# Convolution over sorted edges: groups of seven edge tiles in place of four, source one-hots by fourteen, and one report of TensorE per group

**Trace summary.** How to read it: one execution, slowest core, us unless ns; L and a number is a source line. 1 busy time by engine, 2 the same in 40 slices (tenths; PEclk the granted TensorE clock), 3 DMA queues, 4 the chain that set the end, 5 groups by cost and what they waited for, 6 DMA issues and landing times. The chain is left out here.

```text
span 2564.7 us, 47112 instructions
## 1 busy us (share of the span) xinstructions
PE 2197.1 (86%) x12457; PEld 1817.1 (71%) x12458; DVE 1442.4 (56%) x4035; ACT 834.4 (33%) x2320; POOL 1616.3 (63%) x2085
## 2 busy tenths in 40 slices
PE   6967777778877766578799999999989999995998
PEld 5745656656655544458599999867769999994898
DVE  9865444535544544457622223289977888886111
ACT  2512222222222211116233333345544444441333
POOL 4767777777777777770165555387757777760333
PEclk9988988888789976865799999999989999996999
DMA  5243333333333333333133343332221111111222
GB/s 169 85 111 103 100 101 101 99 102 102 101 102 101 101 103 101 100 102 119 46 125 109 113 142 109 100 112 87 88 74 41 49 45 47 49 43 60 36 37 30
DMA packets 139023, 227.28 MB, mean 89 GB/s; under 512 B 26923, under 2 KB 99456, under 8 KB 138946
## 3 DMA queue, kind: packets, MB, share of 16 engines
q0 software_dynamic: 56240, 142.70, 20.3%
q1 hardware_dynamic: 81186, 82.10, 9.6%
q10 hardware_dynamic: 1520, 1.58, 0.2%
HBM read 174.97 MB, written 51.30 MB: 88 GB/s over the span
## 5 line engine op out<-in xcount | busy, mean ns | idle before, releaser
L945 POOL DMA_INDIRECT all_XN<-h_table,l_srcI x782 | 776.0, 992 | 243.8 <-issue 229.7
L1152 PE MATMUL gcn_acc<-all_XN,gcn_hot 128*128 128x256 f32 x796 | 253.5, 474 | 131.8 <-DMA all_XN<-h_table,l_srcI 113.6
L1152 PE MATMUL gcn_acc<-all_XN 128*128 128x256 f32 x768 | 242.6, 471 | 120.3 <-DMA all_XN<-h_table,l_srcI 98.1
L1152 PEld LDWEIGHTS gcn_acc<-all_XN,gcn_hot 128*128 128x128 f32 x796 | 177.3, 233 | 191.4 <-issue 106.1
L1152 PEld LDWEIGHTS gcn_acc<-all_XN 128*128 128x128 f32 x768 | 167.9, 229 | 175.0 <-issue 91.5
L1858 ACT ACTIVATE moe_hidden<-moe_hid_ps,moe_b 128x128 f32<-128x128 f32 x420 | 131.1, 363 | 277.4 <-PE moe_hid_ps L1939 277.4
L1045 DVE COPY_PREDICATED gcn_last_seen<-gcn_seen_sb,gcn_seen 128x392 f32<-128x392 int32 x98 | 57.6, 588 | 277.2 <-ACT gcn_seen_sb L879 277.1
L879 ACT COPY gcn_seen_sb<-gcn_seen 128x392 f32<-128x392 f32 x98 | 47.5, 485 | 500.9 <-PE gcn_seen L1159 499.6
L1939 PEld LDWEIGHTS moe_hid_ps<-moe_xst,held_held 128*128 128x128 f32 x1680 | 202.9, 192 | 10.3 <-issue 5.7
L1939 PE MATMUL moe_hid_ps<-moe_xst,held_held 128*128 128x128 f32 x1680 | 206.0, 276 | 0.6 <-DVE moe_xst L1879 0.6
L1946 PE MATMUL moe_y_ps<-held_held,moe_hidden 128*128 128x256 f32 x840 | 199.0, 380 | 0.5 <-DVE moe_y L1910 0.5
(11 more groups left out here) (440 smaller groups left out, 4599.4 us busy)
## 6 DMA issues: line engine op xcount, KB each, us to landing
held_held<-in_e_w SPq DMA_DIRECT2D x32, 512.0 KB, 4.7
slots_out<-moe_y SPq DMA_DIRECT2D x105, 128.0 KB
all_XN<-h_table,l_srcI POOLq DMA_INDIRECT x782, 2.8
all_X<-in_x SPq DMA_DIRECT2D x7, 896.0 KB, 11.2
rows_table<-all_XN SPq DMA_DIRECT2D x7, 896.0 KB, 4.2
z_table<-held_held SPq DMA_DIRECT2D x49, 128.0 KB
x_table<-all_XN SPq DMA_DIRECT2D x49, 128.0 KB, 1.7
out<-all_X SPq DMA_DIRECT2D x49, 128.0 KB, 1.7
```

The lines of the kernel that those rows point to most:

```text
L945: nc.gpsimd.indirect_dma_start(msg[b][:, c, :], None, self.h_table, bass.IndirectOffsetOnAxis(self.srcI[:, GE * g + c:GE * g + c + 1], 0)) ...
L1152: last = nc.tensor.matmul(acc[b % NA][:, :], hot[b % NH][:, c, :], msg[b][:, c, :], start=(c == 0), stop=(c == n - 1))
```

**Old kernel.**

- time, median of 3 runs: 2569.66 us (2567.38 to 2570.68)
- the profiled execution's own time: 2566.44 us
- its span: 2564.7 us
- PE (TensorE) busy: 2197.1 us, 86%
- POOL (GpSimd) busy: 1616.3 us, 63%
- DVE (VectorE) busy: 1442.4 us, 56%
- ACT (ScalarE) busy: 834.4 us, 33%
- first gather issued at: 138.20 us
- last gather issued at: 1151.13 us
- granted TensorE clock, 300 to 500 us: 0.87
- the same, 1000 to 1100 us: 0.77
- the same, 1160 to 1240 us (the stage behind): 0.50

**Computes.**

```python
dst = jnp.minimum((6250 * jax.random.uniform(key, (100000,)) ** 2.0).astype(jnp.int32), 99999)
_o = jnp.argsort(dst, stable=True)
src, dst = src[_o], dst[_o]
...
# layer 0, edge_index = (src, dst)
h = x @ W
norm = deg_inv_sqrt[src] * deg_inv_sqrt[dst]
out = jax.ops.segment_sum(h[src] * norm[:, None], dst, num_segments=N)
...
# layer 1, where the roles are swapped: dst, src = edge_index
agg = jnp.zeros_like(x).at[dst].set(x[src])
```

**Patch.** A group has seven edge tiles (112 groups), the message ring has four groups of seven in place of eight of four, and GpSimd may be three groups of seven ahead. The source one-hots cover fourteen edge tiles (56 times), the products for the last edges come per group of seven and ahead of the group's sum, and one semaphore report of TensorE per group stands for both. VectorE adds a group up two turns after its one-hot. An attention tile lies in every group, for 24 of 28 rounds of four groups. The last group has 782 - 7 x 111 = 5 edge tiles; before it had 2.

```diff
-GE = 4
+GE = 7
+BT = 2 * GE
...
-            self.iota_8 = s.sb("iota_8", [P, P, 8], BF16)
+            self.iota_14 = s.sb("iota_14", [P, P, BT], BF16)
...
-        GP = G // 2
+        GP = G
...
-                    by_group = dst_rows[:, :].rearrange("p (c e) -> p c e", c=2)
                     for k, op in enumerate((ALU.min, ALU.max)):
-                        nc.vector.tensor_reduce(reach[:, k, :], by_group, AX_X, op).then_inc(reach_ready, 1)
+                        nc.vector.tensor_reduce(reach[:, k, :], dst_rows[:, :], AX_X, op).then_inc(reach_ready, 1)
...
-        NB = 8
-        NG = 4
-        NH = 8
+        NB = 4
+        NH = 4
         NA = 4
-        NS = 4
+        NS = 2
         NP = 2
-        LAG = 4
-        PT = 2 * GE
-        PAIRS = G // 2
+        LAG = 2
+        BLOCKS = G // 2
+        Q = G // NB
...
-            SLOTS = (0, 1, 2, 4, 5, 6)
-            NK = len(SLOTS)
-            KQ = (T - 1) // NK
+            KQ = (T - 1) // NB
             CHUNKED = 2
             ATT = CHUNKED + KQ
             PLAIN = ATT + KQ
-            assert KQ * NK == T - 1 and NK % 2 == 0 and PLAIN < G // NB and NC + 2 < CHUNKED * NB
+            assert KQ * NB == T - 1 and PLAIN < Q - 1 and NC <= 2 * (CHUNKED * NB - 1) and Q * NB == G
...
                     def place(h, k):
                         after(act, src_hot, 2 * h + 2)
-                        after(act, seen_ready, h - NS + 1)
-                        nc.scalar.activation(hi_hot[k % NS][:, :, :], hi_eq[k % 2][:, :, :], ACT.Copy, scale=self.spot).then_inc(hi_ready, 1)
-
-                    def keep_seen(h, k):
-                        after(act, seen_ready, h + 1)
-                        after(act, lasts_kept, 2 * (h - 1))
-                        nc.scalar.copy(seen_sb[k % 2][:, :].bitcast(F32), seen[k % NP][:, :]).then_inc(seen_copied, 1)
-
-                    def next_tiles(h, k):
-                        after(act, lasts_kept, 2 * h + 2)
-                        nc.scalar.activation(tile_no[k % 2][:, :], tile_no[k % 2][:, :], ACT.Identity, bias=steps[:, 1:2]).then_inc(tile_no_ready, 1)
+                        after(act, summed, 2 * (h - NS + 1))
+                        nc.scalar.activation(hi_hot[k][:, :, :], hi_eq[k][:, :, :], ACT.Copy, scale=self.spot).then_inc(hi_ready, 1)
+
+                    def keep_seen(g, k):
+                        if isinstance(g, int) and g >= G - LAG:
+                            act.wait_ge(ends_seen, g - (G - LAG) + 1)
+                        else:
+                            after(act, summed, g + 1)
+                        after(act, lasts_kept, 2 * (g - 1))
+                        nc.scalar.copy(seen_sb[k][:, :].bitcast(F32), seen[k][:, :]).then_inc(seen_copied, 1)
+
+                    def next_tiles(g, k):
+                        after(act, lasts_kept, 2 * g + 2)
+                        nc.scalar.activation(tile_no[k][:, :], tile_no[k][:, :], ACT.Identity, bias=steps[:, 1:2]).then_inc(tile_no_ready, 1)
...
+                    def step(q, b):
+                        g = NB * q + b
+                        if not isinstance(q, int) or g >= 4:
+                            next_tiles(g - 4, b % 2)
+                        if b % 2 == 0 and (not isinstance(q, int) or g < G):
+                            place(NB // 2 * q + b // 2, b // 2)
+                        if not isinstance(q, int) or g >= 2:
+                            keep_seen(g - 2, b % 2)
+
+                    for g in range(CHUNKED * NB):
+                        step(g // NB, g % NB)
...
                     for g in range(G):
                         b = g % NB
-                        after(pool, summed, g - NG + 1)
+                        after(pool, summed, g - NB + 1)
                         for c in range(edge_tiles(g)):
                             nc.gpsimd.indirect_dma_start(msg[b][:, c, :], None, self.h_table,
                                                          bass.IndirectOffsetOnAxis(self.srcI[:, GE * g + c:GE * g + c + 1], 0)).then_inc(msg_in[b], 16)
...
-                        after(dve, seen_ready, h - NS + 1)
-                        nc.vector.tensor_tensor(lo_hot[k % NS][:, :, :], self.src_lo[:, ds(PT * h, PT)].unsqueeze(1).broadcast_to([P, P, PT]),
-                                                self.iota_8[:, :, :], ALU.is_equal).then_inc(src_hot, 1)
+                        after(dve, summed, 2 * (h - NS + 1))
+                        nc.vector.tensor_tensor(lo_hot[k][:, :, :], self.src_lo[:, ds(BT * h, BT)].unsqueeze(1).broadcast_to([P, P, BT]),
+                                                self.iota_14[:, :, :], ALU.is_equal).then_inc(src_hot, 1)
                         after(dve, hi_ready, h - 1)
-                        nc.vector.tensor_tensor(hi_eq[k % 2][:, :, :], self.src_hi[:, ds(PT * h, PT)].unsqueeze(1).broadcast_to([P, T, PT]),
-                                                self.iota_8[:, 0:T, :], ALU.is_equal).then_inc(src_hot, 1)
+                        nc.vector.tensor_tensor(hi_eq[k][:, :, :], self.src_hi[:, ds(BT * h, BT)].unsqueeze(1).broadcast_to([P, T, BT]),
+                                                self.iota_14[:, 0:T, :], ALU.is_equal).then_inc(src_hot, 1)
 
                     def targets(g, b, q):
...
                     def last_edges(g, b, q):
-                        if b % 2 == 1:
-                            return
-                        h, k = NB // 2 * q + b // 2, b // 2
-                        after(dve, seen_copied, h + 1)
-                        after_alone(dve, self.passed, lasts_kept, 2 * h)
-                        nc.vector.copy_predicated(last_seen[:, :], seen_sb[k % 2][:, :], seen[k % NP][:, :]).then_inc(lasts_kept, 1)
-                        after_alone(dve, self.passed, tile_no_ready, h)
-                        nc.vector.copy_predicated(last_tile[:, :], seen_sb[k % 2][:, :], tile_no[k % 2][:, :]).then_inc(lasts_kept, 1)
+                        k = b % 2
+                        after(dve, seen_copied, g + 1)
+                        after_alone(dve, self.passed, lasts_kept, 2 * g)
+                        nc.vector.copy_predicated(last_seen[:, :], seen_sb[k][:, :], seen[k][:, :]).then_inc(lasts_kept, 1)
+                        after_alone(dve, self.passed, tile_no_ready, g)
+                        nc.vector.copy_predicated(last_tile[:, :], seen_sb[k][:, :], tile_no[k][:, :]).then_inc(lasts_kept, 1)
...
-                    def see(h, k):
+                    def see(g, b, q):
+                        h, k, i = NB // 2 * q + b // 2, b // 2, b % 2
                         after(pe, hi_ready, h + 1)
-                        after(pe, lasts_kept, 2 * (h - NP + 1))
-                        for c in range(PT):
-                            last = nc.tensor.matmul(seen[k % NP][:, c * T:(c + 1) * T], lo_hot[k % NS][:, :, c], hi_hot[k % NS][:, :, c], start=True, stop=True)
-                        last.then_inc(seen_ready, 1)
-
-                    def groups(q, n):
-                        for b in range(n):
-                            sum_up(NB * q + b, b, q)
-                            if b % 2 == 1:
-                                see(NB // 2 * q + b // 2, b // 2)
...
+                            n = NB * (q - CHUNKED) + b + 2
+                            keys_and_values(n, b % 2, P)
+                            see(NB * q + b, b, q)
                             sum_up(NB * q + b, b, q)
-                            if b % 2 == 1:
-                                see(NB // 2 * q + b // 2, b // 2)
-                            if b in SLOTS:
-                                context(n, P)
+                            context(n, P)
...
                     with pe.Fori(ATT, PLAIN) as q:
                         for b in range(NB):
+                            see(NB * q + b, b, q)
                             sum_up(NB * q + b, b, q)
-                            if b % 2 == 1:
-                                see(NB // 2 * q + b // 2, b // 2)
-                            if b in SLOTS:
-                                j = SLOTS.index(b)
-                                attention(NK * (q - ATT) + j + 2, (j + 1) % 2)
-                    with pe.Fori(PLAIN, G // NB) as q:
-                        groups(q, NB)
+                            attention(NB * (q - ATT) + b + 2, (b + 1) % 2)
+                    for g in range(NB * PLAIN, G - LAG):
+                        see(g, g % NB, g // NB)
+                        sum_up(g, g % NB, g // NB)
                     n_groups = wide_count(pe)
-                    for h in range(G // NB * NB // 2, PAIRS):
-                        see(h, h % NS)
-                    for g in range(G // NB * NB, G):
+                    for g in range(G - LAG, G):
+                        see(g, g % NB, g // NB)
+                    for g in range(G - LAG, G):
                         sum_up(g, g % NB, g // NB)
```

(114 more changed lines are left out.)

8 lines of the change are left out of this document (4 added, 4 removed).

**Outcome.** Run time went up by 0.9%.

| | before | after |
|---|---|---|
| time, median | 2567.5 us (10 runs, 2563.3 to 2570.7) | 2590.1 us (8 runs, 2583.1 to 2595.3) |
| ratio | | 1.009, 95% interval 1.0077 to 1.0102 |
| span of the profiled execution | 2564.7 us | 2589.9 us |
| first gather issued at | 138.20 us | 143.15 us |
| last gather issued at | 1151.13 us | 1174.76 us |

What follows compares the result with a forecast made beforehand. GpSimd's queue of 782 gathers was taken to bound the kernel where the change acts. Longer gathers +10 us and a longer end +2 us, nothing saved on the path, sum to +12 us: 2580 us, range 2563 to 2592.

Steps and rivals of the forecast that it cites:

- What bounds the stage: Gather stage: GpSimd's queue of 782 gathers at 1.29 us, about 1,010 us, sets its length; savings on VectorE buy nothing.
- What makes a gather longer: Gather stage: GpSimd waits until the running VectorE operation ends; the 782 transfers lose about 35 us so before the change.
- The size of that term: Gathers: sum of (length less 0.12 us) squared grows from about 140 to 199, by 1.4; 35 us become 49.
- The discount from 14 to 10 us: Longer gathers: +14 us at most, +10 us taken as the likeliest.
- Where that rule ends: Gathers: chance and length of a wait both grow with one VectorE operation's length, so loss follows the sum of squares.
- The start: Ahead of the first gather: the prediction names no change there and adds nothing for it.
- The tail: End of the gather stage: last group has 5 edge tiles instead of 2; three more on PE add about 2 us.
- The other side: Gathers: each VectorE operation costs GpSimd a fixed time; fewer return 10 us, kernel takes 2560 us; chance of faster 0.16.
- A gain from a higher granted clock of TensorE: Gate behind the gather stage: a higher TensorE clock would also make the kernel faster; no size or own chance given.

**Why the prediction was right in direction and too small in size.**

The prediction added 10 us for longer gathers, 2 us for a longer end and nothing for the start, 12 us in all. The kernel took 22.6 us longer (2590.1 in place of 2567.5 us). Between the two profiled executions it was 18.6 us of longer gathers, 1.5 us at the end and 4.9 us at the start. The main cause is that GpSimd's gathers are held up by VectorE operations with both inputs in SBUF, and the change made the one-hots among these longer: one gather takes 1016 ns in place of 992.

**What bounds the stage: right.** The prediction said that GpSimd's chain of 782 gathers sets the length of the stage, and that the 71 us taken from VectorE, the fewer adds and the fewer reports buy nothing. The gathers kept their idle time (243.8 us before, 244.9 after) and GpSimd waited for no buffer.

**What makes a gather longer: right, and the main cause.** The prediction read from two gathers that GpSimd waits at a gather's start until the running VectorE operation ends. After the change one gather takes 1016 ns in place of 992, 18.6 us in all over 782 gathers, because VectorE's one-hots are longer: the lane one-hot of the sources 1.09 us in place of 0.69, the target one-hot 1.09 in place of 0.69. Two runs show it from both sides. With nothing changed but the target one-hots of two groups of four built by one operation (1.22 us), the kernel before went from 2566.2 to 2586.6 us, and its gathers from 992 to 1019 ns. With one operand of the change's target one-hots read from PSUM, their length and number as they were, the gathers fell to 983 ns and the kernel took 2564.7 us, less than the 2568.9 us of the kernel before beside it. So it is not VectorE's being busy that holds GpSimd up, but an operation whose inputs both lie in SBUF. The Trainium skill has this rule in "SBUF — State Buffer", section "Who interferes with whom": a VectorE instruction with two SBUF inputs contends with a GpSimd instruction that reads SBUF, and one with at most one such input outside the 2-port modes does not. The traces agree: target one-hots with one input in PSUM had 90 gathers start inside them and cost those 0.2 us together, and adds into X, one input of which is in PSUM, had 121 gathers start inside them before and cost those 0.1 us. The same section of the Trainium skill tells of a probe in which `tensor_tensor` did not stall a DMA. That differs from what is measured here: the one-hots are that operation, and in the changed kernel a gather begun inside one took up to 0.9 us longer.

**The size of that term: mis-sized.** The prediction let the sum of (length less 0.12 us) squared over operations grow by 1.4, to +14 us, and then took +10 us as the likeliest. It counted both copies under a mask (one keeps the last edge seen, the next its tile number) among the operations that delay, and these do not grow; the first reads its data from PSUM and delays nothing. It also left out the source one-hot of the node tiles. With the operations that do delay (target one-hots, both source one-hots, the copy of the tile number) the sum goes from 123 to 189, by 1.53, and 37.0 us become 57; measured are 55.7. The discount from 14 to 10 us had no measurement behind it.

**Where that rule ends.** By that rule the loss, what the gathers take over the undisturbed 945 ns, goes with the sum of squares. With the change's lane and target one-hots cut in two it gives a loss of 33 us, and 48.5 were measured (2583.9 us). The source lane one-hots' part fell by 11 us, that of the target one-hots not at all (26.4 us), and that of the tile number's copy rose by 4.8. The prediction's step that a gather waits for the one operation that it finds running has exceptions too: two gathers there waited through several operations that followed each other without a gap, one for 2.9 us and one for 1.3. Gathers and VectorE's bursts are not independent: a burst starts when TensorE has summed a group, TensorE starts when a gather has landed, and a delayed gather moves all behind it. A burst set off 0.4 us later moved the parts by up to 5.5 us and the sum from 55.7 to 57.0 us. Why the halves of the target one-hots hold up as many gathers as the whole is open.

**The start: a step that was missing.** The prediction put nothing on the first gather, and it comes 4.9 us later (143.15 us in place of 138.20). The least and greatest destination of each group are now stored to HBM by 4 bytes per partition in place of 8, and GpSimd waits 8.77 us for the landing in place of 4.66. The stores of the node table to HBM at the same time are late as well: one takes 10.5 us in place of 5.3, and the last lands at 141.75 us in place of 136.81, which is what the first gather follows by 1.4 us both times. With two groups to a partition again the wait was 5.15 us, the same store of the table took 5.7 us, and the first gather came at 139.40 us. The number of partitions was 112 with 4 bytes, and 98 and 56 with 8, so the size of a piece is the likelier cause; it was not varied by itself, and why it holds up the stores beside it is open.

**The tail: the size near, the reason right for a third of it.** The last group has five edge tiles in place of two, for which the prediction put 2 us of TensorE's time. The next stage's first transfer comes 9.1 us after the last gather in place of 7.6, so 1.5 us. TensorE's work ends only 0.5 us later after the last gather: ten products took 2.43 us, 0.49 us per edge tile, where the prediction reckoned with 0.8. The other 0.9 us lie between the last add into X and the next stage, and their cause is open. That 1.5 comes near 2 is partly luck.

**The other side: wrong.** Its strongest form was a fixed cost to GpSimd per VectorE operation, by which fewer operations would save 10 us. The kernel before with 98 operations fewer and longer was 20 us slower; the change with 168 more and shorter ones was 17.7 us slower than the kernel before beside it, where the change itself was 22.6. A gain from a higher granted clock of TensorE in the stage behind did not come either: from that stage's first transfer to the end both profiles take the same time within 0.1 us (2564.7 less 1158.8 us, and 2589.9 less 1183.9).

**What to carry to other kernels.**

Where a GpSimd queue of indirect transfers bounds a stage, rate VectorE's operations not by their sum but by how long one of them holds what GpSimd needs: merging them saves VectorE's time and can lengthen the stage. Look in the timeline for transfers longer than the common 945 ns and at what ran when they started; one input in PSUM took the fp32 one-hot out of their way at no cost in its own length (1082 against 1087 ns). A size that a regrouping changes in passing, as 8 bytes to 4 in a small store at the edge of a stage, belongs in the sum.

**What the runs showed of the hardware.**

- A gather that 0.12 us after its start finds a VectorE operation with both inputs in SBUF running ends 0.82 us after that operation does, whatever its length (0.36 to 1.22 us). Over the 82 gathers of the change that started inside a target one-hot with more than 0.12 us of it left, delay and rest of the operation less 0.12 us go together with a correlation of 0.9999. Of some 1,400 such gathers in the seven traces five waited longer, through operations that followed without a gap; the longest took 3.89 us in place of 0.95.
- A copy under a mask whose data lie in PSUM did not delay a gather (before and after, 49 gathers had more than 0.12 us of it left, and lost 0.02 us together); the next one, with its data in SBUF, did (33 and 30 gathers, 5.8 and 5.9 us).
- After issuing the two stores of the bounds, one piece per partition, GpSimd waited 8.0 to 8.9 us for them with 112 pieces of 4 bytes, and 4.3 to 5.2 us with 98 or 56 pieces of 8 bytes. A 256 KB store of another queue, issued 0.5 to 2 us after the first of them, took 9.5 to 10.5 us beside the 4-byte pieces and 4.3 to 5.7 us beside the 8-byte ones.
